# One FP4 rounding step split over three engines, with new instruction lists, in a two-layer decoder

## The chip, the cores and the metric

The program runs on one core of one Trainium2 chip. The metric is device time of one execution in microseconds (us): 213.02 us median of three timed runs of the kernel before (212.78 to 213.3). A difference of about 0.2%, some 0.43 us, is what a measurement of this kernel can tell from no change.

The engines are named as the profile names them: PE (TensorE, matrix products and transposes; PEld is its weight load), DVE (VectorE), ACT (ScalarE), POOL (GpSimd) and SP (SyncE, which issues the DMAs).

## What is computed

Two sequences (b = 0 and 1) of 512 tokens with 128 features go through two decoder layers of three sub-blocks each; every sub-block is followed by a residual addition and a layer normalisation:

1. cosine attention with 8 heads and a causal mask; attention over a context of 77 rows through random features; a gated feed-forward block (352 wide) whose inputs and weights are rounded to FP4 in blocks of 16;
2. single-head attention; windowed attention over the context with 16 heads; a router that sends each token to one of 8 experts.

The change is in the FP4 rounding of the feed-forward block's hidden activations:

```python
def fp4_quant_dequant(x):
    xb = x.reshape(shape[:-1] + (shape[-1] // BLOCK, BLOCK))
    scale = jnp.max(jnp.abs(xb), axis=-1, keepdims=True) / 6.0
    scale = jnp.maximum(scale, jnp.float32(1e-12))
    xn = xb / scale
    idx = jnp.searchsorted(_MID, jnp.abs(xn))
    q = _GRID[idx] * jnp.sign(xn) * scale
    return q.reshape(shape)
...
    h = jax.nn.silu(gate) * y
    return fp4_linear(h, w_down)
```

The grid is 0, 0.5, 1, 1.5, 2, 3, 4, 6, so within one power of two there are two steps.

## The kernel before, in words

**Tiles.** A sequence is four tiles of 128 tokens (t = 0..3); tokens lie on the partitions. All data of both sequences stay on chip after the loads at the start. The two sequences run through the same chain of units (`CHAIN`), interleaved, so that one fills the waits of the other.

**Order.** There is no scheduler. Each engine works through a list written out by hand: `MERGES` holds one string per engine, in which 0 and 1 take the next unit of sequence 0 or 1, `a` and `w` the next step of the first attention, and `p` the next preparation of weights. `order` turns a string into a list, `run` issues the units that the engine takes part in. Engines wait for each other on semaphores; an engine that waits holds up all that stands behind it in its own list. `q2/1` below means unit `q2` of sequence 1.

**Fills.** `FILLS` puts dummy matmuls of 128x512 (identity times identity, L1086 `PS<-identb`) on PE ahead of a unit; they produce nothing that is read and keep PE busy. There are 186.

**The rounding of the hidden activations.** Per tile t of a sequence, in this order:

- `h` on DVE (L907): SiLU of the gate (in SBUF) times the other projection (in PSUM).
- `s` on DVE (L744 to L746): largest magnitude of each block of 16, the scale and its reciprocal. From t = 2 on it first waits for tile t-2 to be finished, as the scales and the work buffers are kept for two tiles.
- `h` on POOL (L440): the activation over the scale, into `hn`.
- `q` on DVE, the function `round_fp4` (L750 to L752): the exponent bits of `hn` are masked out into `hm`; that power of two, at least 1, is multiplied by a magic number (1.5 * 2^22) so that adding it drops all bits below the grid's step; the scaled `hn` is added, into `hq`.
- `q` on POOL (L449, L452): the magic number is subtracted again, and the result is multiplied by the scale.
- `hT` on PE transposes it, ACT copies the transpose out of PSUM (L494), and `down` (d0..d3) on PE multiplies it by the down weights and adds the residual.

All of `hn`, `hm` and the gate's output lie in one arena called `even`, so the rows below read `even<-even`; `hq` is a buffer of its own. The same `round_fp4` also serves the weights and the block's input (`quant_b`, 128x512).

**Around it.** `quant` on DVE (L900, L901) ends the rounding of the block's input: subtraction and scaling, two 128x512 operations. `perf_a`, `perf_o` on DVE finish the context attention and take the statistics for normalisation 2; `norm1_end`, `norm2_end`, `norm3_end` apply normalisations, with `rstd` from POOL (L410, L413), a small product (L728), and the application on DVE (L739) and ACT (L503). `gate` on ACT takes SiLU between two loads of ACT's function table (L600, L605). `self_qk` and `self_s` belong to the single-head attention: scores on PE, row maxima on DVE (L952), exponentials on ACT (L627), and a value row which DVE spreads (L946). `x_q`, `x_qT` are the query of the windowed attention: projection, rotation on DVE (L1001 to L1004), transpose. `y0` to `y3` are the experts.

Of the kernel before, what the change touches and what calls it, by code (L numbers as in the profile page):

```python
# [41 lines left out]
def columns(widths):  # L42
    at, out = 0, {}
    for name, w in widths:
# [34 lines left out]
        "0000p000aaaw0wa01awwa1a1waa1awawwpawa1wap11w1aawwa1aawwwpwawawpaappwwaapwpwaaw0awaa000awwwawwww01001"  # L79
        "110010110011000100101001100a101000101000110010001101110010001100111111001101010011101101101011100100"  # L80
        "010110010111010011010101110011101001011101"),
    "dve": (
        "wa000a1w01110000p0aapwa1111a1ppaappaa0ppwp000a0w1011a011a00a01011w0w00101w1w0w1aa10a01a000a100010100"
        "0a00101a1w0ww0100w1010011a1a110w001a1w010a00111101a1a0011011aww110w11a01w011010000w10w11011w1w101wa0"
        "w0w110100a1www0110110100a1w1101010a11w1001"),
    "act": (
        "000w10000aaw0a1a0waapa1aaw11aaa1waaw1pa1apa1a0wwapaapaappwaapaaaa0w01aaa00001w0111001wpww10111000011"
        "11w101000w0010000010w1110w1000001100011w10000111010001ww01w11011w01111111ww0001w001110a110w00100ww10"
        "0w11011w01110100101010111w0010110010011111"),
    "pool": (  # L90
        "00000000paa0a10aaaaa1aa111aa1aa11wwaa01aaaaapw1aaaaaaaa00wp0aa10aa0w10010ww11100w01110011000wpw10011"
        "w000001010p0000w1ww0w110w00w110w1001w1100010w111w0p0101101110010p10p0110ww1001111p101111w10ww100ww1w"
        "0111111100010101100001w0101w11010000w11111"),
# [3 lines left out]
def order(merge):  # L97
# [17 lines left out]
    ("gate", 1): (1, 5),
    ("up", 1): (6, 6),
    ("hT0", 0): (6, 4),
    ("hT1", 0): (7, 4),
    ("d0", 0): (4, 3),
    ("hT2", 0): (4, 13),  # L120
    ("d1", 0): (0, 1),
    ("hT0", 1): (0, 5),
    ("self_T", 0): (1, 8),
# [1 line left out]
    ("self_s0", 0): (0, 2),
    ("hT1", 1): (0, 1),
    ("self_s3", 0): (2, 3),
    ("hT2", 1): (2, 2),
    ("hT3", 1): (3, 6),
    ("d2", 1): (6, 2),  # L130
# [5 lines left out]
    ("x_s0", 0): (0, 2),
    ("x_T", 1): (0, 9),
    ("x_pT0", 0): (1, 1),
    ("x_q", 1): (1, 2),
    ("x_oT", 0): (4, 9),  # L140
    ("x_pT0", 1): (4, 1),
# [1361 lines left out]
```

## Time and profile before

| | |
|---|---|
| median of 3 timed runs | 213.02 us (212.78 to 213.3) |
| the profiled execution's own time | 214.41 us |
| its span, first to last instruction | 212.6 us |
| mean granted TensorE clock | 0.96 |
| DVE busy | 156.4 us (74%) |
| POOL busy | 84.9 us (40%) |
| ACT busy | 99.7 us (47%) |

Busy time is summed over the whole span. An instruction that is held up after its start counts as busy for all of that time, so a long busy time of a short operation is a wait of another kind. The chain of waits follows the work that ended last backwards from the end.

### The profile page before, as it was taken

To read this page: it belongs to the slowest core of one execution; us is meant where nothing else is said; L and a number is where in the kernel's file an instruction comes from. 1 tells how busy PE (TensorE), PEld (TensorE's weight loads), DVE (VectorE), ACT (ScalarE), POOL (GpSimd) and SP (SyncE) were. 2 spreads that over 40 slices of the span, in tenths; PEclk is the share of its full clock that TensorE was granted. 3 is DMA by queue.
4 is the path that set the end of the run, shared out by engine and by line. 5 is a ranking of instruction groups with operands and counts; after the bars stand their busy time and mean duration, and the time that the engine had idled before them with its cause. 6 is when DMAs were issued, how large, how long until landed. Compare 5 with 4: busy or idle time off the path is not lost.

```text
span 212.6 us, 3099 instructions
## 1 busy us (share of the span) xinstructions
PE 173.7 (82%) x999; PEld 91.3 (43%) x999; DVE 156.4 (74%) x529; ACT 99.7 (47%) x239; POOL 84.9 (40%) x146
## 2 busy tenths in 40 slices
...
GB/s 154 304 159 2 0 3 2 0 0 3 0 0 6 0 0 0 0 3 0 0 0 0 3 2 2 0 0 0 3 0 0 0 3 2 0 3 0 0 0 99
DMA packets 3026, 3.99 MB, mean 19 GB/s; under 512 B 169, under 2 KB 2602, under 8 KB 2883
## 3 DMA queue, kind: packets, MB, share of 16 engines
q1 hardware_dynamic: 3011, 3.80, 6.1%
q8 instruction: 8, 0.13, 0.2%
...
HBM read 3.28 MB, written 0.52 MB: 18 GB/s over the span
## 4 chain that ended last, share of the span: by engine, by line
DVE 44%; PE 35%; POOL 7%; ACT 7%; issue 3%; DMA 2%; POOLq 1%; SPq 0%; ACTq 0%; DVEq 0%
PE PS L1086 27%; PE PS L1099 6%; DVE hbuf L1070 3%; POOL rstd L413 3%; DVE odd L339 3%; DVE even L751 3%; DMA cst<-consts_dram 2%; DVE even L750 2%; DVE hq L752 2%; DVE stats L715 2%; DVE ha L744 2%; ACT odd L627 1%; DVE mxx L1016 1%; PE PS L1139 1%; DVE even L907 1%
## 5 line engine op out<-in xcount | busy, mean ns | idle before, releaser
L1086 PE MATMUL PS<-identb 128*128 128x512 bf16 x186 | 49.3, 398 | 0.0
L1086 PEld LDWEIGHTS PS<-identb 128*128 128x128 bf16 x186 | 18.7, 103 | 19.1 <-issue 5.6
L426 POOL TENSOR_SCALAR_AFFINE_SELECT PR<-PR 128x256 f32<-128x256 f32 x32 | 15.5, 489 | 24.3 <-ACT PR L561 24.2
L494 ACT ACTIVATE even<-PS 128x384 f32<-128x384 f32 (+4 forms) x24 | 11.4, 496 | 28.4 <-PE PS L1099 27.9
L561 ACT ACTIVATE PR<-PS 128x1024 f32<-128x1024 f32 (+3 forms) x32 | 21.4, 700 | 6.8 <-PE PS L1086 6.5
L410 POOL TENSOR_SCALAR veps<-mv 128x4 f32<-128x4 f32 x14 | 3.5, 253 | 48.7 <-DVE mv L721 48.6
L1086 PE MATMUL PS<-PR,odd 128*32 128x384 f32 (+3 forms) x128 | 21.7, 479 | 1.4 <-POOL PR L426 1.4
L1086 PE MATMUL PS<-we,xtbuf 128*128 128x512 f32 x32 | 16.4, 591 | 0.0
L413 POOL TENSOR_TENSOR rstd<-veps,mhalf 128x4 f32<-128x4 f32 x14 | 15.2, 1084 | 1.2
L494 ACT ACTIVATE odd<-PS,ow 128x128 f32<-128x128 f32 x32 | 9.1, 366 | 8.9 <-PE PS L1086 7.7
L1086 PE MATMUL PS<-odd 64*128 64x512 bf16 (+3 forms) x64 | 8.8, 312 | 5.1 <-ACT PR L561 3.8
L494 ACT ACTIVATE odd<-PS 128x64 f32<-128x64 f32 (+4 forms) x20 | 9.2, 504 | 7.1 <-PE PS L1139 3.9
L1099 PE MATMUL PS<-cst,odd 128*128 128x128 f32 (+1 forms) x32 | 5.1, 296 | 8.7 <-DVE odd L739 8.0
L1099 PE MATMUL PS<-cst,even 128*90 128x128 f32 (+1 forms) x56 | 8.2, 278 | 3.4 <-DVE even L901 3.0
L440 POOL TENSOR_TENSOR even<-even,hr 128x352 f32<-128x352 f32 x8 | 6.5, 821 | 11.0 <-DVE hr L746 11.0
L1086 PE MATMUL PS<-wguT,xtbuf 128*128 128x352 f32 x32 | 10.1, 462 | 0.7 <-ACT xtbuf L494 0.7
L449 POOL TENSOR_TENSOR hq<-hq,even 128x352 f32<-128x352 f32 x8 | 7.5, 931 | 8.0 <-DVE hq L752 8.0
L339 POOL COPY odd<-odd 128x96 bf16<-128x96 bf16 x16 | 5.9, 406 | 11.4 <-DVE odd L791 11.4
L1086 PEld LDWEIGHTS PS<-odd 64*128 64x128 bf16 x64 | 2.5, 94 | 18.3 <-ACT PR L561 10.1
L503 ACT ACTIVATE xbuf<-hbuf,nbias,rstd 128x128 f32<-128x128 f32 x12 | 5.2, 485 | 9.6 <-DVE nbias L728 9.5
L503 ACT ACTIVATE xbuf<-PS,nbias,rstd 128x128 f32<-128x128 f32 x12 | 4.6, 455 | 10.4 <-DVE nbias L728 10.4
L627 ACT ACTIVATE odd<-PS,nmx 128x512 f32<-128x512 f32 x8 | 5.5, 687 | 7.8 <-DVE nmx L952 7.8
...
## 6 DMA issues: line engine op xcount, KB each, us to landing
...
```

The lines of the kernel that those rows point to most:

```text
L339: last = copy(dst, part[i][b][:, t, hs, :].unsqueeze(2).broadcast_to([P, 4, len(at), DH0]))
L413: nc.gpsimd.tensor_tensor(out=rstd[b][:, k, :], in0=veps[b][:, k, :], in1=mhalf[:, :], op=ALU.pow).then_inc(rstd_ready[b], 1)
L426: nc.gpsimd.affine_select(out=p, in_=p, pattern=[[0, 2], [1, P]], compare_op=ALU.is_ge, fill=0.0, base=0, channel_multiplier=-1).then_inc( ...
L440: nc.gpsimd.tensor_tensor(out=blocks(hn[b][:, t % 2, :]), in0=blocks(HF[b][:, t, :]), in1=scale(hr, b, t), op=ALU.mult).then_inc(n_ready[b ...
L449: nc.gpsimd.tensor_tensor(out=hq[b][:, t % 2, :], in0=hq[b][:, t % 2, :], in1=hm[b][:, t % 2, :], op=ALU.subtract).then_inc(fp4_ready[b], 1)
L494: return nc.scalar.activation(dst, src, ACT.Copy, scale=scale)
L503: nc.scalar.activation(dst[b][:, t, :], src(t), ACT.Identity, bias=nbias[b][:, k, t:t + 1], scale=rstd[b][:, k, t:t + 1]).then_inc(ready[t ...
L561: nc.scalar.activation(PR[:, n % SLOTS, :, 0:w], PS[:, 2 * (n % 2):2 * (n % 2) + 2, 0:w], ACT.Exp, scale=8.0).then_inc(exp_done, 1)
L627: nc.scalar.activation(E1[b][:, t, :], bank(b, t), ACT.Exp, bias=nmx[b][:, t:t + 1], accum_out=r1[b][:, t:t + 1]).then_inc(e1_ready[b], 1)
L751: settle(TS(out=m, in0=m, scalar1=1.0, scalar2=MAGIC, op0=ALU.max, op1=ALU.mult))
L1086: return nc.tensor.matmul(out_, lhsT, rhs, start=start, stop=stop, skip_group_check=True)
L1099: return nc.tensor.transpose(out_, in_, ident[0:in_.shape[0], 0:in_.shape[0]])
```

## The change

The eight `q` units are made of other operations. The mask on DVE now also sets the bit below the exponent, which turns the power of two 2^e into 1.5 * 2^e: the magic number itself, but for a factor of 2^22 (`UNIT`) and for the lower bound. The factor goes into the other addend, which is made by ACT (`hn` times `BELOW / UNIT`, into `hq`), and comes back when ACT copies the transpose out of PSUM. The lower bound (1.5) is taken twice: inside DVE's second pass, which adds ACT's addend, and by a new POOL operation, which writes the magic number for the subtraction over `hn`. So a `q` is two DVE passes instead of three, three POOL operations instead of two, and one ACT copy more. `round_fp4` stays as it is for the weights and the block's input.

```diff
-MAGIC = 1.5 * 2.0 ** 22
+UNIT = 2.0 ** 22
+MAGIC = 1.5 * UNIT
...
 (pool)
             def q(t):
                 def unit(b):
-                    pool.wait_ge(q_ready[b], t + 1)
+                    n = hn[b][:, t % 2, :]
+                    pool.wait_ge(nb_ready[b], t + 1)
+                    pool.wait_ge(q_ready[b], 2 * t + 1)
+                    nc.gpsimd.tensor_scalar(out=n, in0=hm[b][:, t % 2, :], scalar1=1.5, scalar2=None,
+                                            op0=ALU.max).then_inc(n_ready[b], 1)
                     if t == 0:
                         pool.wait_ge(hpad_set, B)
-                    nc.gpsimd.tensor_tensor(out=hq[b][:, t % 2, :], in0=hq[b][:, t % 2, :], in1=hm[b][:, t % 2, :],
-                                            op=ALU.subtract).then_inc(fp4_ready[b], 1)
-                    pool.wait_ge(fp4_ready[b], t + 1)
+                    pool.wait_ge(n_ready[b], M_AT[t])
+                    pool.wait_ge(q_ready[b], 2 * t + 2)
+                    nc.gpsimd.tensor_tensor(out=hq[b][:, t % 2, :], in0=hq[b][:, t % 2, :], in1=n,
+                                            op=ALU.subtract).then_inc(n_ready[b], 1)
...
 (act)
+            def q(t):
+                def unit(b):
+                    if t >= 2:
+                        act.wait_ge(hq_ready[b], t - 1)
+                    act.wait_ge(n_ready[b], N_AT[t])
+                    copy(hq[b][:, t % 2, :], hn[b][:, t % 2, :], scale=BELOW / UNIT).then_inc(nb_ready[b], 1)
+                return unit
...
-                    copy(HQT[b][:, t, :, :], bank(b, t)[:, 0:FP].rearrange("p (c d) -> p c d", c=FC)).then_inc(hqT_ready[b], 1)
+                    copy(HQT[b][:, t, :, :], bank(b, t)[:, 0:FP].rearrange("p (c d) -> p c d", c=FC), scale=UNIT).then_inc(hqT_ready[b], 1)
...
 (dve)
-                    dve.wait_ge(n_ready[b], t + 1)
-                    round_fp4(hn[b][:, t % 2, :], hm[b][:, t % 2, :], hq[b][:, t % 2, :]).then_inc(q_ready[b], 1)
+                    m, q = hm[b][:, t % 2, :], hq[b][:, t % 2, :]
+                    dve.wait_ge(n_ready[b], N_AT[t])
+                    TS(out=m.bitcast(i32), in0=hn[b][:, t % 2, :].bitcast(i32), scalar1=0x7F800000, scalar2=0x00400000,
+                       op0=ALU.bitwise_and, op1=ALU.bitwise_or).then_inc(q_ready[b], 1)
+                    dve.wait_ge(nb_ready[b], t + 1)
+                    dve.wait_ge(q_ready[b], 2 * t + 1)
+                    STT(out=q, in0=m, scalar=1.5, in1=q, op0=ALU.max, op1=ALU.add).then_inc(q_ready[b], 1)
```

All four lists and the fills are new as well (196 fills instead of 186). One string and some of the fills:

```diff
     "dve": (
-        "wa000a1w01110000p0aapwa1111a1ppaappaa0ppwp000a0w1011a011a00a01011w0w00101w1w0w1aa10a01a000a100010100"
+        "0a0w1awa0w0w1110000ap0pa1w1aa111wappwaapap0papp0w00a0a0111001a101w0a01101aa1wa10a000w00a001111000001"
...
+    ("prep_a", 0): (4, 3),
-    ("perf_T", 1): (0, 8),
-    ("perf_q", 1): (1, 2),
+    ("perf_T", 1): (0, 14),
+    ("perf_q", 1): (1, 5),
+    ("perf_o", 1): (0, 6),
-    ("quant_T", 1): (0, 2),
+    ("quant_T", 1): (0, 12),
-    ("x_T", 0): (0, 3),
-    ("x_q", 0): (0, 6),
-    ("x_qT", 0): (0, 9),
+    ("x_T", 0): (0, 10),
+    ("x_qT", 0): (0, 11),
```

Most units keep their place. On DVE, `perf_o/0` now stands ahead of `norm1_end/1`; `h0/1` behind `h3/0`; `d1/0` ahead of `q0/1`; the other moves are the ones shown below. ACT's new `q` units stand in its list as `gate/0 q0/0 q1/0 quant_T/1 gate/1 hT0/0 q2/0 q0/1 hT1/0 q3/0 hT2/0 hT3/0 q1/1 hT0/1 ... q2/1 self_qk/0 hT1/1 q3/1`. POOL keeps the sequence of its `h` and `q` units but for `h0/1`, which now stands ahead of `h3/0`. Among the experts `y1/1` now stands ahead of `y3/0` on all engines. The line numbers of the new kernel are some ten higher.

First place, DVE at the start of the hidden activations. `even0` is sequence 0's arena and `even1` sequence 1's; the two 128x512 rows on `even1` are `quant/1`. Before:

```order
L752 SCALAR_TENSOR_TENSOR even1<-even1 128x512
L907 TENSOR_TENSOR even0<-even0,PS 128x352
L900 TENSOR_TENSOR even1<-even1 128x512
L901 TENSOR_TENSOR even1<-even1,xsmall1 128x512
L744 TENSOR_REDUCE ha<-even0 128x22
L745 TENSOR_SCALAR hs0<-ha 128x22
L746 RECIPROCAL hr0<-hs0 128x22
```

And after, where `L933` and `L937` are the two passes of `q0/0`:

```order
L756 RECIPROCAL hr0<-hs0 128x22
L933 TENSOR_SCALAR even0<-even0 128x352
L937 SCALAR_TENSOR_TENSOR hq0<-even0,hq0 128x352
L910 TENSOR_TENSOR even1<-even1 128x512
L911 TENSOR_TENSOR even1<-even1,xsmall1 128x512
L917 TENSOR_TENSOR even0<-even0,PS 128x352
```

`quant/1` stood ahead of `s0/0`; now it stands behind `q0/0`, ahead of `h2/0`.

Second place, DVE around `q1/1`. `nbias0` and `xbuf0_0` belong to `norm3_end/0`, the copy into `odd0` to `self_qk/0`. Before:

```order
L728 SCALAR_TENSOR_TENSOR nbias0<-mv0,rstd0 128x4
L739 TENSOR_SCALAR xbuf0_0<-PS,mv0,rstd0 128x128 x2
L750 TENSOR_SCALAR even1<-even1 128x352
L751 TENSOR_SCALAR even1<-even1 128x352
L752 SCALAR_TENSOR_TENSOR hq1<-even1 128x352
L946 COPY odd0<-PS 128x128
L907 TENSOR_TENSOR even1<-even1,PS 128x352
```

And after:

```order
L933 TENSOR_SCALAR even1<-even1 128x352
L937 SCALAR_TENSOR_TENSOR hq1<-even1,hq1 128x352
L738 SCALAR_TENSOR_TENSOR nbias0<-mv0,rstd0 128x4
L749 TENSOR_SCALAR xbuf0_0<-PS,mv0,rstd0 128x128 x2
L917 TENSOR_TENSOR even1<-even1,PS 128x352
L754 TENSOR_REDUCE ha<-even1 128x22
L755 TENSOR_SCALAR hs1<-ha 128x22
L756 RECIPROCAL hr1<-hs1 128x22
```

`q1/1` has moved ahead of `norm3_end/0`, and `self_qk/0` no longer stands ahead of `h3/1`: it now follows `q2/1` and `d0/1`. Behind it, `q3/1` follows one row maximum of sequence 0 instead of three.

Third place, PE at the query of the windowed attention, sequence 0 (`x_T`, `x_q`, `x_qT`, each row with `identb` a group of fills). Before:

```order
L1086 MATMUL PS<-identb 128x512 x3
L1099 MATMUL PS<-cst,xbuf1_0 128x128 x2
L1086 MATMUL PS<-identb 128x512 x6
L1086 MATMUL PS<-wm,xtbuf0 128x128
L1086 MATMUL PS<-rw,cst 128x128
L1086 MATMUL PS<-wm,xtbuf0 128x128
L1086 MATMUL PS<-rw,cst 128x128
L1086 MATMUL PS<-identb 128x512 x9
L1099 MATMUL PS<-cst,even0 128x128 x2
```

And after:

```order
L1101 MATMUL PS<-identb 128x512 x10
L1114 MATMUL PS<-cst,xbuf1_0 128x128 x2
L1101 MATMUL PS<-wm,xtbuf0 128x128
L1101 MATMUL PS<-rw,cst 128x128
L1101 MATMUL PS<-wm,xtbuf0 128x128
L1101 MATMUL PS<-rw,cst 128x128
L1101 MATMUL PS<-identb 128x512 x11
L1114 MATMUL PS<-cst,even0 128x128 x2
```

The fills ahead of `x_q` are gone, those ahead of `x_T` and `x_qT` are more.

## Rows read from the trace of the kernel before

**Rows 1.** The page's chain that ended last, share of the span by engine.
```profile
DVE 44%; PE 35%; POOL 7%; ACT 7%; issue 3%; DMA 2%; POOLq 1%; SPq 0%; ACTq 0%; DVEq 0%
```
**Rows 2.** Stretches: window, length, busy us (instructions) per engine, clock, DMA share, GB/s.
```profile
110.00:120.00 10.00, 8.69 (x59) 6.26 (x58) 9.62 (x22) 1.47 (x3) 6.67 (x8) 1.00 0.00 0
...
156.00:158.00 2.00, 2.00 (x6) 0.78 (x5) 1.83 (x8) 0.00 (x0) 0.97 (x1) 0.52 0.00 0
```
**Rows 3.** Groups of DVE by line and shape: count | busy us, mean ns | idle before.
```profile
L751 DVE TENSOR_SCALAR even<-even 128x352 f32<-128x352 f32 x8 | 5.6, 702 | 0.3
L752 DVE SCALAR_TENSOR_TENSOR hq<-even 128x352 f32<-128x352 f32 x8 | 4.7, 584 | 0.3
L750 DVE TENSOR_SCALAR even<-even 128x352 int32<-128x352 int32 x8 | 4.3, 544 | 0.0
```
**Rows 4.** Groups of POOL by line and shape.
```profile
L426 POOL TENSOR_SCALAR_AFFINE_SELECT PR<-PR 128x256 f32<-128x256 f32 x32 | 15.5, 489 | 24.3 <-ACT PR L561 24.2
L449 POOL TENSOR_TENSOR hq<-hq,even 128x352 f32<-128x352 f32 x8 | 7.5, 931 | 8.0 <-DVE hq L752 8.0
L452 POOL TENSOR_TENSOR PR<-hq,hs 128x352 f32<-128x352 f32 x8 | 6.3, 785 | 0.6
L410 POOL TENSOR_SCALAR veps<-mv 128x4 f32<-128x4 f32 x14 | 3.5, 253 | 48.7 <-DVE mv L721 48.6
```
**Rows 5.** Timeline of DVE: start us, duration us, instruction, [idle before <-releaser].
```profile
79.92 0.87 DVE L715 BATCH_NORM_STATS2 stats<-hbuf 128x6 f32<-128x128 f32 x4
...
90.13 0.66 DVE L900 TENSOR_TENSOR even<-even 128x512 f32<-128x512 f32 x1
...
98.47 0.69 DVE L901 TENSOR_TENSOR even<-even,xsmall 128x512 f32<-128x512 f32 x1
...
105.13 0.52 DVE L744 TENSOR_REDUCE ha<-even 128x22 f32<-128x352 f32 x1 [1.48 <-POOL PR L452]
...
112.05 0.99 DVE L752 SCALAR_TENSOR_TENSOR hq<-even 128x352 f32<-128x352 f32 x1
...
126.41 0.29 DVE L946 COPY odd<-PS 128x128 f32<-128x128 f32 x1 [1.47 <-PE PS L1086]
...
133.14 0.34 DVE L751 TENSOR_SCALAR even<-even 128x352 f32<-128x352 f32 x1
...
135.92 1.14 DVE L967 SCALAR_TENSOR_TENSOR hbuf<-odd,s 128x128 f32<-128x128 f32 x4
...
152.05 2.17 DVE L967 SCALAR_TENSOR_TENSOR hbuf<-odd,s 128x128 f32<-128x128 f32 x4
...
156.28 0.43 DVE L1004 TENSOR_TENSOR even<-even 128x256 f32<-128x256 f32 x1
...
203.02 0.35 DVE L1070 SCALAR_TENSOR_TENSOR hbuf<-PS,ow,xbuf 128x128 f32<-128x128 f32 x1 [0.51 <-PE PS L1086]
```
**Rows 6.** Timeline of POOL.
```profile
90.30 0.57 POOL L410 TENSOR_SCALAR veps<-mv 128x4 f32<-128x4 f32 x1 [7.67 <-DVE mv L721]
...
111.04 1.62 POOL L440 TENSOR_TENSOR even<-even,hr 128x352 f32<-128x352 f32 x2 [1.35 <-DVE hr L746]
...
152.54 1.26 POOL L458 TENSOR_TENSOR hbuf<-xbuf,wm 128x512 f32<-128x512 f32 x1 [3.92 <-ACT xbuf L503]
```
**Rows 7.** Timeline of ACT.
```profile
104.18 1.28 ACT L605 ACT_TABLE_LOAD   x1
108.25 0.49 ACT L494 ACTIVATE even<-PS 128x384 f32<-128x384 f32 x1 [2.79 <-PE PS L1099]
```
**Rows 8.** Timeline of PE.
```profile
47.27 0.84 PE L1086 MATMUL PS<-PR,odd 128*32 128x256 f32 x12
...
85.42 3.19 PE L1086 MATMUL PS<-identb 128*128 128x512 bf16 x14
...
154.46 3.80 PE L1086 MATMUL PS<-identb 128*128 128x512 bf16 x9
158.10 0.38 PE L1099 MATMUL PS<-cst,even 128*128 128x128 f32 x2
```

More of the change, by code:

```diff
@@ L78 @@
     "pe": (
[L79 to L81 removed]
+        "0000010010aaawpwa0aaw1awwaa1awwawawa1wwa1a1pwwawaw1p1awapwaawwpaappwwaapwaaw0wawaap000awwwawwww01010"
+        "110001011110010001000101111100000010111100000000110110011101000001110111000a111101110101111010100100"
+        "010101011011010011010100111101101010101011"),
     "dve": (
[L83 to L85 removed]
+        "0a0w1awa0w0w1110000ap0pa1w1aa111wappwaapap0papp0w00a0a0111001a101w0a01101aa1wa10a000w00a001111000001"
+        "10a000101wwa000101w011011a1101aw1001w000001011110110011www001111110110aa101w00000w11w0a11a1ww0101110"
+        "0110010w10111w0a0aa1w1000wa110w1w10110ww11"),
     "act": (
[L87 to L89 removed]
+        "000100010aa0aa0paawa1waawww11aaa1apaa011aa1apapwaapapapaawpwaawa100aaaa00w0101100100111010010w100ww0"
+        "00w100011p001110w011100001wa001w011w01001101110w00001110w111110110ww1w001w0w10111100101100www001w00w"
+        "100111w10111010100110101w01100111110001101"),
     "pool": (
[L91 to L93 removed]
+        "0010wp001w100p0aaaaa1aaaaaa1a01aaa11aaaaw0aaa1011aaaawaawa0aw00aa0w10a10p01100p0p110110p0p0001000001"
+        "1w1011w000ww000001001wwww1101110101w101w01010100w101110111w011w1w00111w1w0w00w101w000110111000111001"
+        "p1101111110w0w11000010101w00w11w0011p01w11"),
 }
@@ L105 @@
 FILLS = {
-    ("qkv", 0): (0, 1),
     ("qk_T0", 0): (0, 24),
-    ("qk_T1", 1): (6, 1),
-    ("perf_q", 0): (2, 1),
-    ("perf_T", 1): (0, 8),
-    ("perf_q", 1): (1, 2),
-    ("quant_T", 0): (2, 14),
-    ("gate", 0): (0, 5),
-    ("quant_T", 1): (0, 2),
[L115 to L123, printed above, removed]
-    ("self_qk", 0): (0, 2),
[L125 to L130, printed above, removed]
-    ("self_T", 1): (4, 14),
-    ("self_qk", 1): (1, 2),
-    ("x_T", 0): (0, 3),
-    ("x_q", 0): (0, 6),
-    ("x_qT", 0): (0, 9),
[L136 to L141, printed above, removed]
+    ("prep_a", 0): (4, 3),
+    ("perf_q", 0): (2, 2),
+    ("perf_T", 1): (0, 14),
+    ("perf_q", 1): (1, 5),
+    ("perf_o", 1): (0, 6),
+    ("quant_T", 0): (2, 14),
+    ("gate", 0): (0, 4),
+    ("quant_T", 1): (0, 12),
+    ("gate", 1): (1, 2),
+    ("hT0", 0): (6, 1),
+    ("d0", 0): (4, 6),
+    ("hT2", 0): (4, 12),
+    ("self_T", 0): (1, 10),
+    ("self_qk", 0): (0, 2),
+    ("self_s3", 0): (2, 1),
+    ("hT2", 1): (1, 4),
+    ("d1", 1): (1, 3),
+    ("self_T", 1): (4, 14),
+    ("self_qk", 1): (1, 4),
+    ("self_s0", 1): (0, 2),
+    ("x_T", 0): (0, 10),
+    ("x_qT", 0): (0, 11),
+    ("x_T", 1): (0, 13),
+    ("x_o0", 0): (0, 1),
+    ("x_oT", 0): (4, 3),
+    ("x_p", 0): (4, 4),
+    ("x_pT0", 1): (4, 2),
+    ("x_pT1", 1): (4, 3),
+    ("x_o0", 1): (4, 2),
     ("moe_l", 0): (0, 1),
-    ("x_p", 1): (0, 2),
+    ("x_p", 1): (0, 1),
 }
@@ L308, in build @@
         xq_ready, gate_ps, up_ps, silu_done, h_done = sems("xq_ready"), sems("gate_ps"), sems("up_ps"), sems("silu_done"), sems("h_done")
-        r_ready, n_ready, q_ready, fp4_ready = sems("r_ready"), sems("n_ready"), sems("q_ready"), sems("fp4_ready")
+        r_ready, n_ready, q_ready, nb_ready = sems("r_ready"), sems("n_ready"), sems("q_ready"), sems("nb_ready")
+        N_AT, M_AT, S_AT = (1, 2, 5, 8), (3, 6, 9, 11), (4, 7, 10, 12)
         hq_ready, hqT_ps, hqT_ready = sems("hq_ready"), sems("hqT_ps"), sems("hqT_ready")
```

3 lines of the change are left out of this document (2 added, 1 removed).

## The prediction, made before the result was known

> **What bounds the kernel now.** I read first the chain of waits by engine [rows 1]: DVE and PE together hold 79% of it, POOL and ACT 7% each. The chain passes from one engine to another, so a time saved on one counts only where that engine ends last. Next come the stretches [rows 2]: from 110 to 120 us, in the middle of the hidden activations' rounding, DVE is busy for 9.62 of 10 us and POOL for 6.67. That stage, from 97 us (the first `h0`) to 141 us (normalisation 3 of sequence 1), is where the change lies.
>
> The third view is the groups of DVE and POOL [rows 3, 4]. The reader is to see that the 128x352 passes do not cost what their size asks for: the mean of L751 is 0.70 us and of L750 0.54 us, although both stream the same 352 elements. The timeline shows why [rows 5, 6]. The pass at 112.05 us took 0.99 us while POOL ran from 111.04 to 112.66; the other seven of its group take (4.7 - 0.99) / 7 = 0.53 us. Four L967 took 1.14 us at 135.92 and 2.17 us at 152.05, where POOL's addition lies from 152.54 to 153.80. It goes the other way too: POOL's tiny L410, 0.25 us in the mean [rows 4], took 0.57 us at 90.30, while DVE's L900 (90.13, 0.66 us) ended at 90.79. So a DVE pass over SBUF and a POOL operation on SBUF do not overlap; whoever comes second is held and counted as busy. I call this the lock.
>
> The Trainium skill has the same rule ("SBUF — State Buffer", section "Who interferes with whom"): a VectorE instruction with two SBUF inputs, or in a two-port mode, takes turns with a GpSimd instruction that reads SBUF, for the whole instruction; the trace agrees, with 2.17 against 1.14 us. By it the change's second DVE pass and its new maximum, which are released by the same first pass, cannot run side by side.
>
> **The change, part by part.**
>
> *The rounding itself.* Before, three passes: 0.54 + 0.70 + 0.58 = 1.83 us of DVE per tile [rows 3], 14.6 us over eight. After, two: a mask pass, which I take at L750's 0.54, and an addition at L752's 0.53 without a hold. The maximum on POOL is not in the trace. Its nearest rows are L426 (one source, 256 elements, 0.49 us) and L452 (two sources, 352 elements, 0.79 us) [rows 4]; I take 0.54, as it too has one source. The Trainium skill ("GPSIMD Engine Reference", section "Engine selection") calls such one-input work about line rate on GpSimd and sends an elementwise maximum to VectorE; 352 elements at the page's 1.2 GHz are 0.29 us by estimate, and with L410's 0.25 us for a tiny operation it would be 0.54, the same sum.
>
> From `hn` to the subtraction a tile took 1.83 us plus about 0.1 us of hand-over. With the lock it now takes 0.54, then 0.53 and 0.54 one after the other less some 0.15 us of start-up that overlaps, then 0.1: 1.56 us, and where a neighbouring tile's POOL operation holds the second pass, as at 112.05, another 0.46 us in about half of the tiles: 1.8 us. So the change saves about 0.1 us per tile, 0.4 us for the four tiles in a row of one sequence. Bounds: with no lock between the two, 0.54 + 0.54 + 0.1 = 1.2 us, which saves 0.75 us per tile or 3.0 us; with one hold as long as L900 (0.66 us [rows 5]) in every tile, 2.2 us, which loses 0.3 us per tile or 1.2 us. ACT's copy (0.49 us for 384 elements [rows 7]) starts with the mask pass and hides beside it; only `q2/0` stands behind the table load after `gate/1` (1.28 us [rows 7]) and `hT0/0`, and may wait some 0.7 us. It is on the path there, since `s2`, `s3` and the next tiles stand behind it on DVE.
>
> *quant/1 behind q0/0.* It frees `s0/0` of two passes of 0.66 and 0.69 us (L900 at 90.13, L901 at 98.47 [rows 5]), 1.35 us, and fills the gap in which DVE waited 1.48 us for POOL (105.13). But there it meets the maximum, the subtraction and the product of `q0/0` on POOL: both passes have two SBUF inputs, and between POOL's operations each gets the lock once, which sets POOL back by up to the same 1.35 us. Net gain for sequence 0: about nothing (0 to 1.35 us). And sequence 1's gate starts later, by some 5 us, as `quant/1` ended at 99.16 and will now end behind the subtraction of `q0/0`, near 104.5: `h0/1` then waits about 0.8 us on DVE for `up/1`, and `d0/0`, whose PE work now comes behind `up/1`, about as much; `q3/0` and what follows stand behind them. I take +0.5 us for sequence 0 at its last `q`.
>
> *The order around q1/1 and q3/1.* `self_qk/0` no longer holds `h3/1` (1.47 us of wait [rows 5]); `norm3_end/0` goes behind `q1/1`, which gives sequence 1 what it takes from sequence 0; `q3/1` follows one row maximum instead of three. So sequence 1 could gain 1.47 us or more to its normalisation 3. It will not keep all: the scores of sequence 0 now stand on PE between `d0/1` and `hT2/1`, and the normalisation's `rstd` stands in POOL's list behind that of `self_h/0`, which does not move, as sequence 0 lost what sequence 1 won. I let 0.95 us of it through. For the stage from 97 to 141 us that is -0.4 + 0.5 - 0.95 = -0.85 us, with ends of -3.0 (no lock, nothing else) and +1.7 us (1.2 + 0.5).
>
> *Ahead of it, 66 to 97 us.* `perf_o/0` (four L715 of 0.87 us together [rows 5] and their sums, 1.25 us) now stands ahead of `norm1_end/1`, so sequence 1's normalisation comes 1.4 us later. On PE come 6 + 3 + 6 fills more; one costs 3.19 / 14 = 0.23 us [rows 8]. `perf_a/1` had 1.9 us to spare; the delay of the normalisation, ACT's changed order, and six fills ahead of `perf_o/1` use that up and leave +0.45 us (0 to 1.5).
>
> *Attention.* Three fills come ahead of `prep_a` (0.7 us), and two of the three `weigh` steps behind it (8 of 12 matmuls in 0.84 us, 0.56 us [rows 8]) move to an earlier place where PE waits: +0.1 us. Ends: +0.7, if the moved steps find no wait, and -0.6, if the fills find one.
>
> *Query of the windowed attention.* At 154.46 nine fills took 3.80 us, 0.42 each, at a granted clock of 0.52 (156 to 158 us [rows 2, 8]), the lower level of 1.2 GHz: the transpose came at 158.10 although the rotation (156.28, 0.43 us [rows 5]) had ended at 156.71. Now there are 11: at the full clock 11 x 0.23 = 2.5 us, the transpose at 156.9, -1.2 us; at the lower one 4.65 us, +1.0 us. The fills ahead of `x_q` moved ahead of `x_T`, so PE stands idle about as long before; I take -0.1.
>
> *Experts.* DVE waited 0.51 us at 203.02 for PE's last expert product [rows 5], which waits for the buffers of `y1/1`; with `y1/1` ahead of `y3/0` half of it goes: -0.25 us (-0.5 to +0.3).
>
> Sum: -0.85 + 0.45 + 0.1 - 0.1 - 0.25 = -0.65 us. The profiled execution took 214.41 us (212.6 us of span and 1.8 around it), 1.4 us above the median of the timed runs; 214.41 - 0.65 = 213.8 us on its scale, 212.4 us on that of the median.
>
> **Rivals.**
>
> *The passes overlap after all.* If the second pass and the maximum run at once, DVE has at least 8 x 0.34 = 2.7 us less to do (L751 without a hold, 133.14 [rows 5]) in a stage where it is busy 96% of the time. For it speaks that the release is the same for both and POOL's own start-up hides part; against it 0.99 and 2.17 us in [rows 5]. With 3.0 us saved in place of 0.85: 213.02 - 2.8 = 210.2 us.
>
> *Nothing comes through.* Both sequences share every queue; what one wins at `q1/1` the other loses, and the attention of sequence 0 sets the next stage. Then the terms cancel: 213.0 us.
>
> *POOL becomes the bound; slower.* POOL's list is strict. Five maxima (four of sequence 0 and `q0/1`) stand ahead of the `rstd` of sequence 0's normalisation 3, 5 x 0.54 = 2.7 us, against five DVE passes of 0.34 us that are gone, 1.7 us: +1.0 us. It decides from the point at which POOL no longer idles ahead of its subtraction, where it now waits 8.0 us in all for DVE [rows 4]. Then the stage gives +1.0 in place of -0.85, and the sum is 213.02 + 1.2 = 214.2 us; with a full hold per tile, +1.7, it would be 214.9.
>
> That the change does not do what it says is no rival here: the lists shown above have one DVE row less in every `q`.
>
> **How the numbers follow.** Forecast, 212.4 us, chance 0.40, its own range 211.4 to 213.4; overlap 0.20; nothing 0.12; POOL's bound 0.28. A measurement of this kernel can tell 0.2%, 0.43 us, from no change, so faster means under 212.6. The forecast's share: 0.25 faster, 0.13 same, 0.02 slower; overlap all faster; nothing 0.03, 0.07, 0.02; POOL's bound 0.03 same, 0.25 slower. In all faster 0.48, same 0.23, slower 0.29. The range runs from 209.6, past the overlap case by half of what an averted lower clock gives, to 214.9, POOL's bound with its full hold.
>
> **What would show it.** In the new profile: the second DVE pass (L937) with a mean near 0.9 us instead of 0.53, or the maximum (L445) near 0.9 instead of 0.54, shows the lock; both short would show the overlap. L910 and L911 of sequence 1 between 102 and 106 us with more than 0.9 us, or a subtraction (L451) far over 0.93, show what `quant/1` pays. `perf_a/1` starting behind a wait for PE shows the fills' cost, the granted clock around 154 to 158 us the query's. POOL's idle time ahead of L451 near zero would make the POOL rival true. I am wrong in the mechanism if the passes are short and the time is still above 212.6.

## The result: slower by half a per cent, and the profile after

The changed kernel took 214.02 us (median of 22 runs), the kernel before 212.87 us beside it (22 runs): a ratio of 1.0054, 95% interval 1.003 to 1.0077, so slower by about 1.15 us. The prediction had 212.4 us and faster as the likeliest; what came lies nearest its rival "POOL becomes the bound", 214.2 us. The two profiled executions took the same time, 214.39 us after (span 212.3) and 214.41 before (span 212.6), since the one before lies 1.5 us above its median. So the comparison has to be made by stages.

First the groups by line and shape, POOL and then DVE (count | busy us, mean ns | idle before):

```profile
L445 POOL TENSOR_SCALAR even<-even 128x352 f32<-128x352 f32 x8 | 10.0, 1246 | 0.2
L451 POOL TENSOR_TENSOR hq<-hq,even 128x352 f32<-128x352 f32 x8 | 7.9, 986 | 0.8
...
L937 DVE SCALAR_TENSOR_TENSOR hq<-even,hq 128x352 f32<-128x352 f32 x8 | 7.1, 892 | 0.9 <-ACT hq L496 0.2
L754 DVE TENSOR_REDUCE ha<-even 128x22 f32<-128x352 f32 x8 | 4.1, 511 | 4.3 <-POOL PR L454 4.2
...
L933 DVE TENSOR_SCALAR even<-even 128x352 int32<-128x352 int32 x8 | 4.0, 498 | 0.0
```

DVE's two passes took 0.50 us for the mask (0.54 was reckoned) and 0.89 for the addition, near the 0.9 that the prediction named as the sign of the lock: 1.39 us in place of 1.83 [rows 3]. The maximum (L445) did not: 1.25 us in the mean where the prediction took 0.54. The last column of L451 is the second thing to see. POOL idles 0.8 us in all ahead of its subtraction, where it idled 8.0 us before [rows 4]; and DVE waits for POOL's product (L454) ahead of the block maxima for 4.2 us in all, where it waited 1.8 us before (L744).

The stretches of 10 us say the same (busy us of PE, PEld, DVE, ACT, POOL; then PE's clock). DVE had 9.62 us from 110 to 120 us and POOL 6.67 [rows 2]; now it is POOL that has no time left:

```profile
110.00:120.00 10.00, 8.36 (x57) 6.02 (x54) 7.05 (x16) 3.16 (x8) 9.21 (x10) 1.00 0.01 2
120.00:130.00 10.00, 7.38 (x36) 3.95 (x36) 6.72 (x19) 3.37 (x8) 9.51 (x11) 1.00 0.00 0
```

And the chain of waits, piece by piece in order of time (start, us, what), from `q0/1` to `s3/1`:

```profile
119.76 0.94 POOL hq L451
...
120.76 0.79 POOL PR L454
...
121.63 0.24 POOL veps L406
...
121.94 0.94 POOL rstd L409
...
122.95 0.56 POOL even L436
123.52 0.68 issue
124.19 1.11 POOL even L445
...
125.38 0.93 POOL hq L451
...
126.39 0.80 POOL PR L454
...
127.21 0.53 DVE ha L754
```

For 7.4 us the chain is POOL's own list. Left out are pieces of at most 0.08 us each, nearly all issue; the one shown, 0.68 us, lies within the `h` of POOL (L436), which took 1.16 us there instead of 0.79, beside DVE's L937. The `rstd` of normalisation 3 of sequence 0 (L406, L409) stands behind the maximum of `q0/1`, and `s3/1` (L754) behind the product of `q1/1`.

The stages, in us between DVE instructions of the profiled executions (the first `nbias`, L738 here, of a normalisation; the first `h0`; the end of the last DVE instruction):

| stage | before | after | new operations, old lists (e1) | old operations, new lists (e2) |
|---|---|---|---|---|
| to normalisation 1 of sequence 0 | 70.17 | 67.35 | 67.41 | 67.20 |
| to the first `h0` | 27.14 | 27.77 | 27.14 | 27.76 |
| to normalisation 3 of sequence 1 | 44.23 | 47.11 | 48.50 | 43.91 |
| to normalisation 5 of sequence 1 | 21.05 | 20.51 | 20.58 | 20.51 |
| to normalisation 6 of sequence 0 | 15.80 | 15.58 | 15.80 | 15.58 |
| to the end of DVE's work | 31.08 | 30.84 | 31.08 | 30.84 |

The hidden activations' stage (third line) lost 2.9 us where the prediction had -0.85. Before's profile lost time elsewhere: its clock was 0.83 from 50 to 60 us, and 0.52 from 156 to 158 us [rows 2]; the changed kernel's profile has 1.00 in both, and 0.79 from 102 to 110 us, inside the third stage.

### The profile page after: what moved, and what is told of

Same layout as the page of the kernel before. It is cut to its first block and busy times, and to the rows that moved or that the text cites. A ratio compares the mean times of both kernels' runs of the same rounds, so it can differ in the third digit from the quotient of the medians.

```text
span 212.3 us, 3153 instructions
## 1 busy us (share of the span) xinstructions
PE 171.3 (81%) x1009; PEld 91.9 (43%) x1009; DVE 153.9 (72%) x521; ACT 103.0 (49%) x247; POOL 96.7 (46%) x154
## 5 line engine op out<-in xcount | busy, mean ns | idle before, releaser
L1101 PE MATMUL PS<-identb 128*128 128x512 bf16 x196 | 48.6, 386 | 0.0
L422 POOL TENSOR_SCALAR_AFFINE_SELECT PR<-PR 128x256 f32<-128x256 f32 x32 | 16.1, 509 | 23.8 <-ACT PR L563 23.5
L406 POOL TENSOR_SCALAR veps<-mv 128x4 f32<-128x4 f32 x14 | 3.7, 267 | 46.1 <-DVE mv L731 46.0
L563 ACT ACTIVATE PR<-PS 128x1024 f32<-128x1024 f32 (+3 forms) x32 | 20.9, 699 | 5.4 <-PE PS L1101 5.2
L1101 PE MATMUL PS<-PR,odd 128*32 128x512 f32 (+3 forms) x128 | 18.1, 444 | 0.8 <-POOL PR L422 0.8
L409 POOL TENSOR_TENSOR rstd<-veps,mhalf 128x4 f32<-128x4 f32 x14 | 15.0, 1070 | 1.2
L1101 PE MATMUL PS<-wguT,xtbuf 128*128 128x352 f32 x32 | 11.7, 526 | 1.2 <-ACT xtbuf L496 1.2
L436 POOL TENSOR_TENSOR even<-even,hr 128x352 f32<-128x352 f32 x8 | 7.0, 880 | 10.1 <-DVE hr L756 10.1
L445 POOL TENSOR_SCALAR even<-even 128x352 f32<-128x352 f32 x8 | 10.0, 1246 | 0.2
L1101 PEld LDWEIGHTS PS<-wguT,xtbuf 128*128 128x128 f32 x32 | 6.7, 215 | 6.1 <-ACT xtbuf L496 2.2
```

The costliest lines, as they stand in the source:

```text
L406: nc.gpsimd.tensor_scalar(out=veps[b][:, k, :], in0=mv[b][:, k, :, 1], scalar1=EPS, scalar2=None, op0=ALU.add).then_inc(veps_ready, 1)
L409: nc.gpsimd.tensor_tensor(out=rstd[b][:, k, :], in0=veps[b][:, k, :], in1=mhalf[:, :], op=ALU.pow).then_inc(rstd_ready[b], 1)
L422: nc.gpsimd.affine_select(out=p, in_=p, pattern=[[0, 2], [1, P]], compare_op=ALU.is_ge, fill=0.0, base=0, channel_multiplier=-1).then_inc( ...
L436: nc.gpsimd.tensor_tensor(out=blocks(hn[b][:, t % 2, :]), in0=blocks(HF[b][:, t, :]), in1=scale(hr, b, t), op=ALU.mult).then_inc(n_ready[b ...
L445: nc.gpsimd.tensor_scalar(out=n, in0=hm[b][:, t % 2, :], scalar1=1.5, scalar2=None, op0=ALU.max).then_inc(n_ready[b], 1)
L563: nc.scalar.activation(PR[:, n % SLOTS, :, 0:w], PS[:, 2 * (n % 2):2 * (n % 2) + 2, 0:w], ACT.Exp, scale=8.0).then_inc(exp_done, 1)
```

## The experiments

Theory P: the maximum is dear on POOL and makes POOL's strict list the bound. Rival L: the new lists and fills cost it. Rival C: only the stretches of low clock differ.

### Operations alone, lists alone

```diff
 e1: the changed kernel with the tables of the kernel before
-MERGES, FILLS of the changed kernel
+MERGES, FILLS of the kernel before; on ACT: gate/0 q0/0 quant_T/1 q1/0 gate/1
 e2: the kernel before with the tables of the changed kernel
```

> The new rounding (two VectorE passes, ScalarE's scaled copy, GpSimd's maximum) in the lists and fills of before; ScalarE's copies of q0 and q1 of sequence 0 stand ahead of quant_T/1 and gate/1, where the lists of before have nothing. Theory P (the maximum, 1.08 to 1.38 us on GpSimd, makes GpSimd's list the bound of the hidden-activation stage): slower than before by at least as much as the whole change, 214 to 215.5 us, with GpSimd busy over 9 of 10 us between 110 and 130 us. Rival L (the new places of quant/1 and self_T/1 and the fills cost it, the operations nothing): 212.3 to 213.0, no slower than before. Rival C (only the stretches of low PE clock differ): within 0.3 us of before at equal mean clock.

Measured: 216.18 us, ratio to before 1.0179 (1.0134 to 1.0224).

> The rounding of before (three VectorE passes, no maximum on GpSimd) in the new lists and fills. Theory P: the lists are not the cause, so this is not slower than before: 211.5 to 213.0 us, GpSimd between 110 and 130 us busy under 8.5 of 10 us. Rival L: as slow as the whole change, 214 us or more, as quant/1 still meets the subtraction of q0/0 and self_T/1 still lies beside norm4_b/0. Rival C: within 0.3 us of before at equal mean clock.

Measured: 211.82 us, ratio 0.9944 (0.9913 to 0.9976).

The operations cost 3.5 us and the lists gain 0.9 us, so L falls. C falls by the third stage, which both e1 and the kernel before ran at the full granted clock: 48.50 against 44.23 us. Together the two do not add up to the change's 1.15 us (3.5 - 0.9 = 2.6): the new lists seem to suit the new operations by another 1.4 us, only just more than the intervals leave open. e1's price was above the range expected. Part of it is not the maximum's: DVE's addition idled 1.9 us for ACT's copies, which the old list has no places for, against 0.2 us in the changed kernel.

### Without the maximum, and maximum and subtraction on VectorE

```diff
 e3, POOL:
-tensor_scalar(out=n, in0=hm, scalar1=1.5, op0=max)
-tensor_tensor(out=hq, in0=hq, in1=n, op=subtract)
+tensor_tensor(out=hq, in0=hq, in1=hm, op=subtract)
 e4: both gone from POOL; on DVE behind the addition, and in ACT's copy of hT:
+STT(out=q, in0=m, scalar=1.5, in1=q, op0=max, op1=subtract)
-scale=UNIT
+scale=-UNIT
```

> The changed kernel without GpSimd's maximum: the subtraction takes the mask's result itself, so values under the smallest step are not rounded to it. Theory P: five maxima of 1.08 to 1.38 us leave the path of sequence 0 and three more that of sequence 1; GpSimd idles ahead of its subtraction again and the time falls by 1.5 to 4 us, to 210 to 212.5. Rival L: the collisions of quant/1 and self_T/1 remain; 213.7 to 214.2. Rival C: the same as the changed kernel at equal mean clock.

Measured: 210.53 us, ratio 0.9882 (0.9835 to 0.9929). e3 leaves the lower bound out of the subtraction, so it is a probe and no replacement. POOL's subtraction waits again:

```profile
L445 POOL TENSOR_TENSOR hq<-hq,even 128x352 f32<-128x352 f32 x8 | 7.8, 971 | 4.7 <-DVE hq L931 4.7
```

> The changed kernel with maximum and subtraction together on VectorE: a third VectorE pass gives max(m, 1.5) - q, the sign undone by a scale of -UNIT in the copy of hT; GpSimd keeps the product alone. Of GpSimd 8 x (1.1 + 0.99) = 17 us leave, to VectorE come 8 x 0.55 to 0.95 = 4.4 to 7.6 us. Theory P: GpSimd is no longer the bound and VectorE has about its load of before; faster than the changed kernel by 1 to 3 us, 211 to 213. Rival L: 213.5 or more. Rival V (VectorE bounds the stage whatever GpSimd does): slower than the changed kernel by up to 2 us, 214 to 216.

Measured: 210.36 us, ratio 0.9876 (0.9839 to 0.9914): a full rounding, with one DVE pass more than the changed kernel, and 3.7 us faster. The groups of e4 (two SCALAR_TENSOR_TENSOR passes, then POOL's product):

```profile
L928 DVE SCALAR_TENSOR_TENSOR hq<-even,hq 128x352 f32<-128x352 f32 x8 | 5.8, 721 | 0.9 <-ACT hq L487 0.2
L930 DVE SCALAR_TENSOR_TENSOR hq<-even,hq 128x352 f32<-128x352 f32 x8 | 4.7, 583 | 0.3
...
L445 POOL TENSOR_TENSOR PR<-hq,hs 128x352 f32<-128x352 f32 x8 | 6.6, 826 | 9.3 <-DVE hq L930 9.3
```

The addition fell from 0.89 to 0.72 us by itself: four of its eight passes took over 0.8 us, against seven in the changed kernel. POOL waits 9.3 us for DVE. The rival by which VectorE bounds the stage whatever POOL does is out.

### What the maximum costs by itself

```diff
 e5, at the end of POOL's list of the kernel before, hq into unused places:
+max 1.5; mult 1.5; add 1.5; max 1.5 + 0.5; mult 1.5 + 0.5; copy
+tensor_tensor add, subtract, mult; max 1.5 on 352, 176 and 64 columns
```

> The kernel before with twelve GpSimd operations behind its last unit, when VectorE and ScalarE have nothing more over SBUF to do: on 128x352 one-source maximum, multiplication, addition, maximum and addition in one, multiplication and addition in one, a copy, two-source addition, subtraction, multiplication, the maximum again; then the maximum on 176 and on 64 columns. Only their durations are read. Theory D (the maximum itself is dear on GpSimd): 1.08 us for it alone with nothing beside it, and the one-source multiplication and addition well under, about the 0.67 us that the copy of 256 columns (0.49 us) gives by its columns. Rival S (a one-source operation with a constant costs this whatever it computes): all one-source operations at 1.05 to 1.10. Rival H (1.08 was still a hold by another engine): the maximum at 0.55 to 0.7.

Measured, in this order (timeline of POOL: start, us); DVE's last instruction ends at 207.87 us and ACT's at 208.07, so all but the first stand alone:

```profile
207.32 1.10 POOL L488 TENSOR_SCALAR PR<-hq 128x352 f32<-128x352 f32 x1 [0.36 <-DVE nbias L747]
208.38 1.11 POOL L489 TENSOR_SCALAR PR<-hq 128x352 f32<-128x352 f32 x1
209.45 1.11 POOL L490 TENSOR_SCALAR PR<-hq 128x352 f32<-128x352 f32 x1
210.53 1.40 POOL L491 TENSOR_SCALAR PR<-hq 128x352 f32<-128x352 f32 x1
211.89 0.49 POOL L492 TENSOR_SCALAR PR<-hq 128x352 f32<-128x352 f32 x1
212.33 0.48 POOL L493 COPY PR<-hq 128x352 f32<-128x352 f32 x1
212.78 0.92 POOL L494 TENSOR_TENSOR PR<-hq 128x352 f32<-128x352 f32 x1
...
215.43 1.09 POOL L497 TENSOR_SCALAR PR<-hq 128x352 f32<-128x352 f32 x1
216.49 0.65 POOL L498 TENSOR_SCALAR PR<-hq 128x176 f32<-128x176 f32 x1
217.10 0.37 POOL L499 TENSOR_SCALAR PR<-hq 128x64 f32<-128x64 f32 x1
```

Rival H is out, as the maximum took 1.09 us with nothing beside it. Rival S holds for a maximum, a multiplication or an addition alone (1.10 us each), but not for every one-source operation: multiplication and addition in one took 0.49, a copy 0.48, while maximum and addition in one took 1.40. The maximum is no dearer than a plain addition of a constant, but dearer than adding two tiles (0.92). From 64 to 352 columns it grows by 2.5 ns a column, (1.10 - 0.37) / 288. (The 0.49 us for 256 columns that the expectation calls a copy is the select L426.)

The same length put back and lengthened in the changed kernel:

```diff
 e9:
-scalar1=1.5, scalar2=None, op0=max
+scalar1=1.0, scalar2=0.0, op0=mult, op1=add
 e10:
+scalar1=1.5, scalar2=0.0, op0=max, op1=add
```

> The changed kernel with GpSimd's maximum replaced by a multiplication by 1 and an addition of 0 in one operation, which took 0.49 us where the maximum took 1.10; the result is the mask's, so the maximum is left out of the subtraction. It has the price that the prediction took for the maximum (0.54). If only that price was wrong, this comes out where the prediction put the whole change, 212.0 to 212.7 us, and between no maximum (210.5) and the changed kernel (214.0): 210.5 + 3.5 x 0.49 / 1.10 = 212.1. Rival T (with any third GpSimd operation between the passes the hand-over and the holds decide, not its length): 213.3 or more. Rival B (GpSimd bounds only beyond a length, and 0.49 us still hides): 210.3 to 211.2.

> The changed kernel with an addition of 0 behind the maximum in the same GpSimd operation: the same values, but 1.40 us instead of 1.10. If GpSimd's list is the bound, every such operation ahead of sequence 1's normalisation 3 is paid in full or nearly: 0.3 us x 3.2 (what a microsecond of the operation was worth between no maximum and the maximum, 3.5 / 1.10) to 0.3 x 8 = 2.4, so 215.0 to 216.4. If the maximum's length hides beside VectorE and only its presence costs: 214.0 to 214.4.

Measured: e9 212.43 us, ratio 0.998 (0.9947 to 1.0012); e10 215.5 us, ratio 1.0128 (1.0081 to 1.0175). Their groups of that operation, e9 and then e10:

```profile
L445 POOL TENSOR_SCALAR even<-even 128x352 f32<-128x352 f32 x8 | 5.7, 709 | 0.2
```

```profile
L445 POOL TENSOR_SCALAR even<-even 128x352 f32<-128x352 f32 x8 | 12.1, 1509 | 0.2
```

Like e3, e9 leaves the lower bound out of the subtraction. By the operation's length alone (0, 0.49, 1.10, 1.40 us) the time goes 210.53, 212.43, 214.02, 215.50: between 2.6 and 4.9 us per microsecond from one length to the next, 3.2 to 3.9 counted from none. Each time has an interval of some 0.5 to 1 us to either side, so a difference between these slopes is not shown. Both rivals of e9 are out, and that of e10 nearly (its interval begins at 214.3 us). With nearly the price that the prediction took, the kernel comes out at 212.43 us; its interval (211.4 to 212.8 us) holds the forecast and no change as well.

The clock does not make this difference. In the third stage e3 took 42.40 us and e8, further down, which has the maximum and the same lists but for one POOL unit behind that stage, 45.83, both at a granted clock of 1.00 throughout: 3.4 us for the maximum.

### The two moved steps

```diff
 e7, e11 (changed kernel, and e4), DVE and ACT:
-h0/0 s0/0 h1/0 s1/0 q0/0 quant/1        q0/0 q1/0 quant_T/1
+h0/0 quant/1 s0/0 h1/0 s1/0 q0/0        q0/0 quant_T/1 q1/0
 e8, e12 (changed kernel, and e4), POOL:
-d3/1 self_T/1 norm4_end/0 x_T/0
+d3/1 norm4_end/0 self_T/1 x_T/0
```

> The changed kernel with quant of sequence 1 again ahead of s0/0 on VectorE, and quant_T/1 ahead of q1/0 on ScalarE. Theory P: sequence 0's first reciprocal, and with it GpSimd's list, starts 1.35 us later, while the holds of 1.3 us (pass of quant 0.96 for 0.69, subtraction 1.30 for 0.93) go; GpSimd is never idle after that, so 214.0 to 215.3. Rival Q (the collision at q0/0 and the late up/1, 1.9 us of waiting of h0/1, set the stage): 212.0 to 213.3.

Measured: 214.56 us, ratio 1.0068 (1.004 to 1.0096), which cannot be told from the changed kernel's and lies in the range of theory P; rival Q is out.

> The kernel with maximum and subtraction on VectorE (210.4 us), with quant of sequence 1 ahead of s0/0 on VectorE and quant_T/1 ahead of q1/0 on ScalarE. GpSimd is no bound here, so this shows what the new place of quant is worth by itself. Theory: sequence 1's gate starts earlier and h0/1 no longer waits for up/1 (2.53 us in the profiled execution), but sequence 0's list starts 1.35 us later: within 0.6 us, 209.9 to 211.0. Rival (the late up/1 is the cost of the new place, as the prediction had it with +0.5 us): 209.0 to 209.8. Rival (the new place is what makes the new lists faster): 211.1 to 211.8.

Measured: 207.82 us, ratio 0.9758 (0.9716 to 0.9799); six of its seven runs lie between 207.75 and 209.44 us; the seventh took 566.58 us and is not in the ratio. So without the bound on POOL the new place of `quant/1` costs 2.5 us, more than any side had. PE's timeline in e4 and then in e11 shows what it costs (transpose of `quant_T/1`; products of `gate/1` and `up/1`):

```profile
101.68 0.66 PE L1107 MATMUL PS<-cst,even 128*128 128x128 f32 x4 [2.41 <-DVE even L902]
...
103.02 6.69 PE L1094 MATMUL PS<-wguT,xtbuf 128*128 128x352 f32 x16 [0.26 <-ACT xtbuf L487]
```

```profile
100.92 0.60 PE L1117 MATMUL PS<-cst,even 128*128 128x128 f32 x4
...
102.21 5.09 PE L1104 MATMUL PS<-wguT,xtbuf 128*128 128x352 f32 x16 [0.26 <-ACT xtbuf L497]
```

With `quant/1` late, PE stood still for 2.41 us behind its twelve fills, and the same sixteen products took 6.69 us instead of 5.09, with the granted clock at its lower level in part of that stretch. Of the 3.2 us by which the third stage differs (44.13 against 40.96) these products are 1.6. The mean granted clock over whole runs goes the same way: 0.981 to 0.989 in e11's five runs near 207.8 us, 0.964 to 0.976 in e4's, so the 2.5 us hold clock as well as waiting. In the two rows of windows, e4 and then e11, the clock is the third number from the right:

```profile
102.00:110.00 8.00, 7.75 (x26) 4.55 (x24) 5.03 (x14) 4.68 (x5) 1.91 (x3) 0.79 0.00 0
```

```profile
102.00:110.00 8.00, 7.79 (x36) 5.13 (x37) 7.06 (x18) 5.97 (x10) 3.22 (x5) 1.00 0.00 0
```

The wait of 1.66 to 2.41 us stands in all eight profiled executions with the late `quant/1` (the changed kernel, e2, e3, e4, e8, e9, e10, e12), the slower products in four of them (the changed kernel, e4, e9, e12); the six with the early one (the kernel before, e1, e5, e6, e7, e11) have neither. Why the clock falls in one execution and not in another is open. In e7 the same earlier gate won nothing. PE's row there shows a new wait for POOL, 2.55 us, and the clock, third number from the right, was low behind that wait instead:

```profile
109.54 0.55 PE L1124 MATMUL PS<-cst,PR 128*128 128x128 f32 x3 [2.55 <-POOL PR L464]
```

```profile
110.00:114.00 4.00, 4.00 (x17) 2.67 (x16) 1.69 (x6) 1.37 (x3) 3.40 (x5) 0.57 0.00 0
```

How much of e7's time is the wait for POOL and how much the clock is not shown.

> The changed kernel with GpSimd's additions of self_T/1 behind the rstd of norm4_end/0, as before. Theory: norm4_b/0 on VectorE takes 1.13 us again, not 3.15, and norm5_end/0 comes 0.9 us sooner, but the query stage of sequence 0 gives most of it back, as it did in the other direction (norm5_end/0 to norm6_end/0 13.85 us in the new lists, 14.82 in the old): within 0.4 us of the changed kernel. Rival: the whole collision of 2.0 us is on the path: 212.0 to 213.0.

> The kernel with maximum and subtraction on VectorE, with GpSimd's additions of self_T/1 behind the rstd of norm4_end/0. Theory (what norm4_b/0 wins, 2.0 us, comes back in the query of the windowed attention): within 0.4 us of 210.4. Rival (it is on the path): 208.4 to 209.8.

Measured: e8 213.66 us, ratio 1.0035 (1.0007 to 1.0063); e12 210.9 us, ratio 0.9911 (0.9878 to 0.9944), 0.5 us above e4, whose interval it overlaps, and just outside the 0.4 us that the theory allowed; neither is as fast as its rival had it. In the changed kernel `norm4_b/0` is held by POOL's additions of `self_T/1`, DVE's row and POOL's:

```profile
142.95 3.15 DVE L1001 SCALAR_TENSOR_TENSOR hbuf<-odd,rstd 128x128 f32<-128x128 f32 x4
```

```profile
143.31 2.64 POOL L460 TENSOR_TENSOR odd<-xbuf,wm 128x512 f32<-128x512 f32 x2 [1.12 <-ACT xbuf L505]
```

These 3.15 us were new and looked like a cause. They are none: in e8 normalisation 5 of sequence 0 came 5.77 us after normalisation 3 of sequence 1, in place of 6.66, and normalisation 5 of sequence 1 came 14.82 us after that, in place of 13.85. What one sequence wins the other gives back.

### The same rounding in the old lists

```diff
 e6: e4's operations, the tables MERGES and FILLS of the kernel before (ACT as in e1)
```

> The rounding with maximum and subtraction on VectorE (GpSimd keeps the product) in the lists and fills of before, ScalarE's copies of q0 and q1 of sequence 0 ahead of quant_T/1 and gate/1. Theory P: GpSimd is no bound here either, so it is faster than the new operations in these lists (216.2 us) by 4 us or more and near the kernel before: 211.0 to 212.5, the lists' 0.9 us behind the same rounding in the new lists (210.4). Rival (VectorE bounds the old lists, and a third pass over two SBUF sources costs 8 x 0.2 us more than before): 213.5 to 214.5.

Measured: 212.97 us, ratio 0.9984 (0.995 to 1.0018), half a microsecond above what P expected and short of the rival: 3.2 us of e1's 3.5 are gone. Its third stage took 43.21 us against 48.50 in e1. Against e4 the old lists cost 2.6 us, more than the 0.9 of e2; only 1.1 us of it have a row (the addition's wait for ACT's copies, which the old list has no places for). The mean granted clock was lower as well, 0.944 to 0.958 in e6's runs against 0.964 to 0.976 in e4's; how much of the rest that makes is open.

The best version is e11: maximum and subtraction on VectorE, the new lists, and `quant/1` in its old place, 2.4% faster than the kernel before.

## Why the prediction was wrong, point by point

**The step that failed** is a term of the sum: "I take 0.54, as it too has one source". The maximum costs 1.10 us alone and 1.25 in place. Both rows taken as its neighbours were of other instructions: L426 is a select (0.49 us for 256 elements), L452 multiplies two tiles (0.79), and the true price lies outside both [rows 4]. The only row of a TENSOR_SCALAR, L410's addition on four columns at 0.25 us, gives the start and not the price of a column. e9 shows what this term was worth: at 0.49 us alone (0.71 in place) the kernel took 212.43 us, 1.6 us less than the change and no longer slower than before. That it met the forecast of 212.4 to the tenth is luck, as other terms were off in both directions.

The third stage's 2.9 us divide by the profiles: the lists took 0.3 us off it (e2, 43.91 against 44.23), the new operations in these lists put 1.9 on (e8, 45.83 against 43.91), and the lower clock during `gate/1` and `up/1` some 1.3 (47.11 against 45.83). The first is near the forecast, -0.45 for both moved places together (0.5 - 0.95). The second is the miss, 1.9 where -0.4 stood, and the third is a term that the sum had not.

The prediction quoted the Trainium skill ("GPSIMD Engine Reference", section "Engine selection") for about line rate on one-input work, 0.54 us by estimate. Copy (0.48 us) and multiplication with addition (0.49) come near that; a maximum, multiplication or addition with one constant (1.10) does not, and the measurement decides. The other advice in the same row of the Trainium skill, that an elementwise maximum belongs on VectorE, agrees with e4, which moved the maximum and the subtraction there and took 3.7 us less.

**From `hn` to the subtraction.** Reckoned at 1.8 us, 2.2 at most. At `q1/0`, with POOL's `h2/0` beside it in both kernels, the mask began at 103.72 us and the subtraction at 106.08: 2.36 us, against 1.79 before (106.10 to 107.89). After, by the timelines of DVE and of POOL, and then before, likewise:

```profile
103.72 0.28 DVE L933 TENSOR_SCALAR even<-even 128x352 int32<-128x352 int32 x1
104.11 0.94 DVE L937 SCALAR_TENSOR_TENSOR hq<-even,hq 128x352 f32<-128x352 f32 x1
```

```profile
103.89 0.79 POOL L436 TENSOR_TENSOR even<-even,hr 128x352 f32<-128x352 f32 x1 [1.17 <-DVE hr L756]
104.64 1.36 POOL L445 TENSOR_SCALAR even<-even 128x352 f32<-128x352 f32 x1
106.08 0.93 POOL L451 TENSOR_TENSOR hq<-hq,even 128x352 f32<-128x352 f32 x1
```

```profile
106.10 0.28 DVE L750 TENSOR_SCALAR even<-even 128x352 int32<-128x352 int32 x1
```

```profile
107.89 0.94 POOL L449 TENSOR_TENSOR hq<-hq,even 128x352 f32<-128x352 f32 x1 [0.83 <-DVE hq L752]
```

The tile took 0.57 us more, where 0.1 less was forecast. Most of this miss is the maximum's surplus over the price taken, 1.10 - 0.54 = 0.56 us.

**The lock** showed, and oftener than the half of the tiles that the sum had: L937 took 0.85 to 1.06 us in seven tiles and 0.53 in the one at 122.94, where it began just ahead of POOL's next operation and POOL was held instead. Most of DVE's hold is not the maximum's work, as e3 has 0.84 us in the mean without it. On POOL it was a small part: of the maximum's 10.0 us 8 x 1.10 = 8.8 are price and 1.2 hold. And it is no rule for every DVE pass over SBUF, as the prediction put it: the block maximum L754 took its 0.51 us at 114.62, beside POOL's maximum of 114.29 (1.38 us).

**POOL's bound.** The rival named the place (the maxima ahead of the `rstd` of normalisation 3) and its sign (idle time ahead of the subtraction near zero, seen as 0.8 us), and gave 214.2 us. Its size rested on the same 0.54: five maxima against five passes of 0.34, +1.0 us. At 1.10 it is 5 x (1.10 - 0.34) = 3.8 us, near e1's 4.27 us in the stage. With 3.8 in place of 1.0 its sum would have been 217.0 us. That 214.2 lies near 214.02 is luck: the lists gain 0.9 us and suit the new operations by 1.4, which happens to come near the 2.8 us that the maximum was priced too low.

**quant/1 behind q0/0.** "Net gain about nothing", +0.5 us for the late gate: in the changed kernel it cannot be told from nothing (e7), perhaps because POOL's list hides it; in e4 it costs 2.5 us (e11). The late gate was seen; that PE's wait could bring the lower clock for the gate's products was not. In the changed kernel's profile that is 1.7 us of products (6.69 against 5.00 in e8).

**Ahead of the stage**: +0.45 us forecast, +0.63 measured (27.77 against 27.14); every profile with the new lists has 27.75 to 27.78. Of those with the old lists e5 and e6 have 27.83 and 27.84, but with the clock at 0.77 and 0.76 from 90 to 97 us; the two at 1.00 have 27.14. **Query**: -0.1 forecast; 20.51 against 20.58 us in e1, which has the old lists and full clock there. The 0.5 us more that the profile of before lost is the low clock's: e5, the same program up to its end, has 20.58 us at a clock of 1.00 from 154 to 160. **Experts**: -0.25 forecast, and the profiles show -0.24. It goes with the lists: 31.08 us in the kernel before, e1 and e6, 30.81 to 30.85 in every profile with the new lists. No run moves `y1/1` alone, so that it is the cause is not shown. **Attention**: +0.1 forecast. The stage took 67.2 to 69.0 us in the new lists and 67.4 to 70.2 in the old, as the low clock fell; a tenth cannot be read from that, and it stays open. So does where e2's gain of 0.9 us lies, since its stages from the first `nbias` on add up to 0.7 us less than before's, 0.5 of it the low clock's.
